# A ternary MLP's output product in f16 halves, with its weights made ternary in an earlier stage

### What is the reference?

```python
def _L1_ffn_ref(x, W1, b1, W2, b2):           # x: 4096 rows of 128; W1 512x128, W2 128x512
    def _ternary(w):
        scale = jnp.maximum(jnp.mean(jnp.abs(w)), 1e-08)
        w_t = jnp.clip(jnp.round(w / scale), -1.0, 1.0)
        return w + jax.lax.stop_gradient(w_t - w)
    h = jnp.einsum('bsd,fd->bsf', x, _ternary(W1)) + b1
    h = jax.nn.gelu(h, approximate=False)
    return jnp.einsum('bsf,df->bsd', h, _ternary(W2)) + b2

x = _layernorm(x + _L0_attn_ref(x, ...))      # stage_a
x = _layernorm(x + _L0_ffn_ref(x, ...))       # stage_b: attention, then 8 experts, 2 of them per row
x = _layernorm(x + _L1_attn_ref(x, ...))      # stage_c
x = _layernorm(x + _L1_ffn_ref(x, W1, b1, W2, b2))   # stage_d
```

### What was edited?

The ternary weights are made in `stage_b_routed`, and `stage_d` receives both as f16. The Gelu is evaluated twice per bank, into f32 and into f16; VectorE (banks 1 and 3) and GpSimd (banks 0 and 2) subtract the two into a low half. The output product and the bias run in f16, high half and low half. The loops are unrolled, rows are read from `x_all` without a DMA to a buffer, and SyncE issues the stores.

```diff
 # stage_b_routed, TensorE: after the counts of the last segment, before the experts
+            pe.wait_ge(total_ready, 1)
+            pe.wait_ge(consts_set, B2_ZERO)
+            nc.tensor.matmul(ps_row[:, COL:COL + 2], ones[:, :], total[:, :], start=True, stop=True)\
+              .then_inc(sum_ready, 1)
 # stage_b_routed, VectorE
+            def ternary():
+                dve.wait_ge(sum_ready, 1)
+                nc.vector.tensor_scalar(scale[:, :], ps_row[:, COL:COL + 2], 1.0 / (4 * D * D), 1e-8, ALU.mult, ALU.max)
+                dve.drain()
+                nc.vector.reciprocal(rscale[:, :], scale[:, :])
+                dve.drain()
+                for j in range(2):
+                    src = w[f"D_W{j + 1}"][:, :]
+                    nc.vector.tensor_scalar(tern[:, :], src, rscale[:, j:j + 1], None, ALU.mult)
+                    dve.drain()
+                    nc.vector.tensor_scalar(tern[:, :], tern[:, :], MAGIC, None, ALU.add)
+                    dve.drain()
+                    nc.vector.tensor_scalar(tern[:, :], tern[:, :], -MAGIC, None, ALU.add)
+                    dve.drain()
+                    nc.vector.tensor_scalar(tern[:, :], tern[:, :], -1.0, 1.0, ALU.max, ALU.min)
+                    dve.drain()
+                    nc.vector.tensor_tensor(tern[:, :], tern[:, :], src, ALU.subtract)
+                    dve.drain()
+                    nc.vector.tensor_tensor(w[f"D_t{j + 1}"][:, :], src, tern[:, :], ALU.add).then_inc(w["D_made"], 1)
+                    dve.drain()
...
             b2_low()
+            for j in range(2):
+                last = nc.vector.tensor_reduce(total[:, j:j + 1], w[f"D_W{j + 1}"][:, :], AX_X, ALU.add,
+                                               apply_absolute_value=True)
+            last.then_inc(total_ready, 1)
             for q in range(QS, 2 * QS):
                 y_low(q)
             choose(1)
             place(1)
             table(1)
             weights(1)
+            ternary()
             lower(0)
 # stage_d
+    BY_POOL = (0, 2)
+    def lower(eng, nc_eng, i, j, ready):
+        eng.wait_ge(h_ready, i * C + j + 1)
+        nc_eng.tensor_tensor(hl[:, i % 2, j, :], hf[:, i % 2, j, :], hh[:, i % 2, j, :], ALU.subtract)\
+            .then_inc(ready, 1)
 # stage_d, SyncE: the loads of x_in are gone
+            for i in range(TURNS):
+                sp.wait_ge(final_ready, i + 1)
+                sp.dma_start(out_rows[i * BANK:(i + 1) * BANK, :].rearrange("(t p) d -> p t d", p=P),
+                             final[:, i % 2, :, :]).then_inc(stored[i % 2], 16)
 # stage_d, GpSimd
+            for j in BY_POOL:
+                lower(pool, nc.gpsimd, 0, j, low_pool)
+            for i in range(TURNS):
+                if i + 1 < TURNS:
+                    for j in BY_POOL:
+                        lower(pool, nc.gpsimd, i + 1, j, low_pool)
+                power(i)
 # stage_d, TensorE, outputs(i)
-                pe.wait_ge(h_ready, i * C + C)
+                pe.wait_ge(low_pool, (i + 1) * len(BY_POOL))
+                pe.wait_ge(low_dve, (i + 1) * (C - len(BY_POOL)))
                 for t in range(TM):
+                    s = slice(t * P, (t + 1) * P)
                     for j in range(C):
-                        nc.tensor.matmul(ps_out[p][:, t, :], h[:, p, j, t * P:(t + 1) * P], wt2[:, j * P:(j + 1) * P],
-                                         start=(j == 0), stop=False)
-                    last = nc.tensor.matmul(ps_out[p][:, t, :], ones_row[:, :], w["D_b2"][:, :],
-                                            start=False, stop=True)
+                        cols = wt2[:, j * P:(j + 1) * P]
+                        nc.tensor.matmul(ps_out[p][:, t, :], hh[:, p, j, s], cols, start=(j == 0), stop=False)
+                        nc.tensor.matmul(ps_out[p][:, t, :], hl[:, p, j, s], cols, start=False, stop=False)
+                    nc.tensor.matmul(ps_out[p][:, t, :], ones_h[:, :], b2h[:, :], start=False, stop=False)
+                    last = nc.tensor.matmul(ps_out[p][:, t, :], ones_h[:, :], b2l[:, :], start=False, stop=True)
 # stage_d, ScalarE, gelu(i)
-                    nc.scalar.activation(h[:, p, j, :], ps_h[j][:, :], ACT.Gelu, bias=w["D_b1"][:, j:j + 1])\
-                        .then_inc(h_ready, 1)
+                    nc.scalar.activation(hf[:, p, j, :], ps_h[j][:, :], ACT.Gelu, bias=w["D_b1"][:, j:j + 1])
+                    nc.scalar.activation(hh[:, p, j, :], ps_h[j][:, :], ACT.Gelu, bias=w["D_b1"][:, j:j + 1])\
+                        .then_inc(h_ready, 1)
 # stage_d, ScalarE, order
+            x_hi(0)
+            nc.scalar.copy(b2h[:, :], w["D_b2"][:, :]).then_inc(bias_step, 1)
+            x_hi(1)
+            gelu(0)
+            for i in range(TURNS):
+                if i + 1 < TURNS:
+                    gelu(i + 1)
+                if i + 2 < TURNS:
+                    x_hi(i + 2)
 # stage_d, VectorE, order
+            x_lo(0)
+            dve.wait_ge(bias_step, 2)
+            nc.vector.tensor_tensor(b2l[:, :], w["D_b2"][:, :], b2h[:, :], ALU.subtract).then_inc(bias_step, 1)
+            x_lo(1)
+            low(0)                      # lower() of the banks that GpSimd doesn't take
+            for i in range(TURNS):
+                if i + 1 < TURNS:
+                    low(i + 1)
+                if i + 2 < TURNS:
+                    x_lo(i + 2)
+                finish(i)
```

More of the change, by code:

```diff
@@ L1183, in stage_b_routed @@
     eight = c.sb("m_eight", [2 * E * C, P], F16)
+    ones = c.sb("m_ones", [P, P])
+    total = c.sb("m_total", [P, 2])
+    scale = c.sb("m_scale", [P, 2])
+    rscale = c.sb("m_rscale", [P, 2])
+    tern = c.sb("m_tern", [P, BANK])
     xT = c.sb("m_xT", [P, PB, 2, 2 * P], F16)
@@ L1215, in stage_b_routed @@
     xy_step = c.sem("m_xy_step")
+    total_ready = c.sem("m_total_ready")
+    sum_ready = c.sem("m_sum_ready")
     def pair_of(u):
@@ L1280, in _ @@
                                     base=0, pattern=[[0, E], [1, ST]], channel_multiplier=0).then_inc(consts_set, 1)
+            nc.gpsimd.memset(ones[:, :], 1.0)
             nc.gpsimd.memset(b2s[:, :, :], 0.0).then_inc(consts_set, 1)
@@ L1629, in finish_step @@
                     fin_normalise(nc, dve, fin, x_all, g, 1, 0, Q)
+            def ternary():
[18 more added lines that the diff above has]
+                    dve.drain()
+            dve.wait_ge(w["D_ready"], W_D)
             for q in range(QS):
@@ L2200, in stage_d @@
     C = 4
-    MAGIC = 1.5 * 2.0 ** 23
-    x_in = c.sb("d_x_in", [P, 2, TM, D])
+    BY_POOL = (0, 2)
     xTh = c.sb("d_xTh", [P, 2, BANK], F16)
     xTl = c.sb("d_xTl", [P, 2, BANK], F16)
-    h = c.sb("d_h", [P, 2, C, BANK])
+    hf = c.sb("d_hf", [P, 2, C, BANK])
+    hh = c.sb("d_hh", [P, 2, C, BANK], F16)
+    hl = c.sb("d_hl", [P, 2, C, BANK], F16)
     rows = c.sb("d_rows", [P, TM, D])
@@ L2211, in stage_d @@
     rstd = c.sb("d_rstd", [P, TM])
[L2212 to L2218, removed]
+    ones_h = c.sb("d_ones_h", [1, P], F16)
+    b2h = c.sb("d_b2h", [1, D], F16)
+    b2l = c.sb("d_b2l", [1, D], F16)
+    wt1, wt2 = w["D_t1"], w["D_t2"]
     ps_x = c.ps("d_ps_x", [P, BANK])
@@ L2221, in stage_d @@
     ps_out = [c.ps(f"d_ps_out{j}", [P, TM, D]) for j in range(2)]
-    ps_sum = c.ps("d_ps_sum", [P, 2])
-    x_in_ready = [c.sem(f"d_x_in_ready{j}") for j in range(2)]
     x_turned = c.sem("d_x_turned")
@@ L2227, in stage_d @@
     xTl_ready = c.sem("d_xTl_ready")
[L2228 to L2232, removed]
+    bias_step = c.sem("d_bias_step")
     h_made = c.sem("d_h_made")
     h_ready = c.sem("d_h_ready")
+    low_dve = c.sem("d_low_dve")
+    low_pool = c.sem("d_low_pool")
     out_ready = c.sem("d_out_ready")
@@ L2255, in _, with power @@
         def _(sp):
[L2256 to L2265, removed]
+            out_rows = out.rearrange("b n d -> (b n) d")
+            for i in range(TURNS):
+                sp.wait_ge(final_ready, i + 1)
+                sp.dma_start(out_rows[i * BANK:(i + 1) * BANK, :].rearrange("(t p) d -> p t d", p=P),
+                             final[:, i % 2, :, :]).then_inc(stored[i % 2], 16)
         @block.gpsimd
         def _(pool):
[L2269 to L2278, removed]
+            def power(i):
+                pool.wait_ge(var_ready, i + 1)
+                nc.gpsimd.tensor_tensor(rstd[:, :], mv[:, :, 1], mhalf[:, 0:TM], ALU.pow).then_inc(rstd_ready, 1)
+            nc.gpsimd.memset(ones_h[:, :], 1.0).then_inc(bias_step, 1)
+            for j in BY_POOL:
[5 more added lines that the diff above has]
+                power(i)
         @block.tensor
@@ L2282, in _, with turn_x, hidden @@
             pe.wait_ge(consts_ready, CONSTS)
[L2283 to L2289, removed]
+            def turn_x(i):
+                if i > 0:
                     pe.wait_ge(xTl_ready, i)
                 for t in range(TM):
-                    rows = x_all[:, i * TM + t, :] if here else x_in[:, p, t, :]
```

(92 more changed lines are left out.)

### What does the profiler show before the change?

How to read it: one execution, slowest core, us unless ns; L and a number is a source line. 1 busy time by engine, 2 the same in 40 slices (tenths; PEclk the granted TensorE clock), 3 DMA queues, 4 the chain that set the end, 5 groups by cost and what they waited for, 6 DMA issues and landing times. The chain is left out here.

```text
span 1565.8 us, 39102 instructions
## 1 busy us (share of the span) xinstructions
PE 1280.0 (82%) x13563; PEld 904.7 (58%) x13563; DVE 1134.0 (72%) x2916; ACT 901.9 (58%) x1858; POOL 750.9 (48%) x1002
## 2 busy tenths in 40 slices
PE   6999999967888888642999867877888898998697
PEld 3777777753444444341666535655666666766565
DVE  4888888854666666471445756999989999999644
ACT  5777777724556566320222235777777787887442
POOL 0344433342444444468724625666666656565312
PEclk9999999986999999755999988999999999999889
DMA  6344444233000000001423310000000000000011
GB/s 189 62 89 87 87 87 87 54 61 135 8 7 10 7 7 0 2 19 50 112 59 84 81 33 13 10 18 9 15 11 12 5 9 5 5 0 2 15 48 34
DMA packets 122258, 63.73 MB, mean 41 GB/s; under 512 B 92947, under 2 KB 114196, under 8 KB 122134
## 3 DMA queue, kind: packets, MB, share of 16 engines
q1 hardware_dynamic: 114102, 40.16, 11.2%
q0 software_dynamic: 6464, 16.79, 3.8%
q10 hardware_dynamic: 1568, 5.11, 0.8%
HBM read 18.38 MB, written 16.52 MB: 22 GB/s over the span
## 5 line engine op out<-in xcount | busy, mean ns | idle before, releaser
L217 POOL TENSOR_TENSOR a_onhl<-a_on,a_onhl 128x384 f16<-128x384 f32 (+1 forms) x96 | 90.2, 944 | 210.8 <-ACT a_onhl L392 210.7
L1787 POOL TENSOR_TENSOR c_ogl<-c_og,c_ogh 128x256 f16<-128x256 f32 x128 | 90.9, 710 | 182.7 <-ACT c_ogh L2032 182.7
L915 ACT ACTIVATE b_probs<-b_ps_st 128x384 f32<-128x384 f32 x256 | 112.2, 493 | 57.7 <-PE b_ps_st L800 54.2
L1797 POOL TENSOR_SCALAR_AFFINE_SELECT c_sc<-c_sc 128x1024 f16<-128x1024 f16 x128 | 145.3, 1135 | 0.0
L2094 DVE SCALAR_TENSOR_TENSOR c_sc<-c_ps_sc,c_sc 128x384 f16<-128x384 f32 x256 | 129.9, 548 | 18.7 <-ACT c_sc L2017 18.4
L2017 ACT ACTIVATE c_sc<-c_ps_sc 128x384 f16<-128x384 f32 x256 | 112.9, 500 | 52.7 <-PE c_ps_sc L1899 52.3
L1479 ACT ACTIVATE m_hh<-m_ps_h 128x512 f16<-128x512 f32 x78 | 46.6, 597 | 166.8 <-PE m_ps_h L1390 164.2
L1897 PE MATMUL c_ps_sc<-c_qT,c_kT 64*128 64x256 f32 x512 | 92.5, 432 | 42.8 <-DVE c_sc L2094 42.1
L1607 DVE SCALAR_TENSOR_TENSOR m_hl<-m_ps_h,m_hh 128x512 f16<-128x512 f32 x78 | 53.9, 691 | 101.2 <-ACT m_hh L1479 99.7
L975 DVE TENSOR_REDUCE b_negmax<-b_ps_sc 128x4 f16<-128x512 f32 (+1 forms) x128 | 116.8, 958 | 11.1 <-PE b_ps_sc L779 11.1
L1914 PE MATMUL c_ps_att<-c_vh,c_sc 128*128 128x65 f16 x1536 | 94.0, 196 | 32.3 <-POOL c_sc L1797 30.3
(11 more groups left out here) (329 smaller groups left out, 4598.2 us busy)
## 6 DMA issues: line engine op xcount, KB each, us to landing
moe_rows<-b_zeros ACTq DMA_DIRECT2D x2, 2496.0 KB, 11.9
moe_out<-fin_tiles SPq DMA_DIRECT2D x78, 64.0 KB
a_piece<-in_L_ffn_W_dram POOLq DMA_DIRECT2D x8, 512.0 KB, 5.8
a_x_in<-in_L_attn_x_dram SPq DMA_DIRECT2D x16, 128.0 KB, 5.5
out_dram<-d_final POOLq DMA_DIRECT2D x8, 256.0 KB, 2.7
b_x_in<-x_all SPq DMA_DIRECT2D x14, 128.0 KB, 2.0
c_x_in<-x_all SPq DMA_DIRECT2D x14, 128.0 KB, 2.0
a_piece<-in_L_attn_w_qkv_dram POOLq DMA_DIRECT2D x3, 512.0 KB, 5.7
```

The source lines that it names most:

```text
L217: nc.gpsimd.tensor_tensor(onhl[:, p, t, 1, m0 * P:m1 * P], on[:, n % 2, 0:(m1 - m0) * P], onhl[:, p, t, 0, m0 * P:m1 * P], ALU.subtract).t ...
L915: nc.scalar.activation(probs[:, g % 2, hh, :], ps_st[hh % 2][:, 0:SC], ACT.Exp, scale=EXP_SCALE)\
L1787: nc.gpsimd.tensor_tensor(ogl[:, p, :, at], og[:, m % 2, :, :], ogh[:, p, :, at], ALU.subtract)\
L1797: nc.gpsimd.affine_select(out=diag, in_=diag, compare_op=ALU.is_ge, fill=0.0, base=0, pattern=[[0, 4], [0, 2], [1, P]], channel_multiplier ...
```

### What were the times without the change?

| | |
|---|---|
| median of three | 1558.73 us (1558.1 to 1566.39) |
| the profiled execution's own time, its span | 1567.48 us, 1565.8 us |
| PE, PEld, DVE busy | 82%, 58%, 72% |
| ACT, POOL busy | 58%, 48% |
| mean granted TensorE clock | 0.923 |
| stage_d in the profile | 1483.4 us to 1565.8 us |

### What happened to the run time?

Run time stayed within half a per cent, down by 0.4%.

The kernel after takes 1557.52 us (median of 20 runs, 1552.7 to 1561.92), the kernel before 1563.1 us (median of 20, 1558.1 to 1569.16; its first three had given 1558.73). The ratio is 0.996, 95% interval 0.9948 to 0.9972: about 6 us faster, and outside the predicted 1543 to 1555 us. A change within 0.5% had been given a chance of 0.26. The profiled execution spans 1556.7 us.

A forecast was written before the change was run, and what follows sets the result against it. TensorE bounded stage_d at 8.08 us a turn; ScalarE's loop of 6.9 to 7.2 us was to take over. Stage, store and routing summed to about 10 us less, less about 0.5 for clock: 1549 us, range 1543 to 1555.

The forecast's parts named there:

- The step that failed: In a turn of stage_d, VectorE was to need about 6.4 us, just below ScalarE's loop of 6.9 to 7.2 us.
- ScalarE's loop of 6.9 to 7.2 us: In stage_d, eight Gelus (4.85 us), row split (0.6), VectorE's low half (0.7) and a hidden bank (0.43) were to bound a turn.
- The rival, the lower clock: In stage_d, TensorE at 1.2 GHz makes 4.4 us 8.8, a turn 8.8, the end about 1562 us; no separate chance given.
- The f16 product on TensorE: In stage_d, 40 output products of about 0.055 us were to take 2.2 us, TensorE's work about 4.4 us a turn.
- The start: At stage_d's start, the first Gelu was to move from 1490.90 to near 1489.2 us, after second row split and table load.
- The step that ternary weights made in the routing cost little: In the routing, 6.9 us of ternary steps were to fit into VectorE's 31.47 us idle before the first expert's low half.
- The sums ahead of them: In the routing, 1.3 us of sums ahead of the second segment might cost up to 1 us.
- The end: At stage_d's end, last rows were to be ready near 1551.3 us instead of 1561.4; SyncE's store might save 1 us more.

### Why was the prediction wrong?

**The main cause.** The kernel became 0.4% faster (ratio 0.996, 0.9948 to 0.9972), about 6 us where 10 were forecast, because a turn of the last stage takes 8.1 us after the change as before it. TensorE no longer sets it; VectorE does, and VectorE is held up by GpSimd: in a turn VectorE idles only for the 1.1 to 1.2 us of GpSimd's power (the reciprocal root of the variance). TensorE waits up to 2.8 us a turn for VectorE. GpSimd makes two of the four low halves by subtractions of 128x512 (1.16 us each) and starts them when its power is done, which is when VectorE starts to normalise. The four normalises take 2.7 to 2.9 us in place of 1.11. With GpSimd's subtractions left out the normalises took 1.11 us, the turn 6.82 us and the stage 67.3 us in place of 74.8. With the same subtractions started after the normalises these took 1.11 us again and the stage 70.4 us. So the contention cost about 7.5 us of the stage.

**The step that failed.** "VectorE needs about 6.4 us and stays just below." The prediction put VectorE's work at 6.4 us a turn and GpSimd's new subtractions beside it at no cost. The 6.4 us fits durations of the kernel before, in which GpSimd had no such subtractions. The work was sized rightly: a turn of 8.10 us with its normalises at 1.11 instead of 2.81 us would be 6.4, and with GpSimd's subtractions left out VectorE's turn was 6.82 us with 0.34 of waiting for ScalarE in it. But the 1.11 us of the normalises measured 2.7 to 2.9 beside the new GpSimd work, and that makes the turn 8.1. The change puts new GpSimd work beside VectorE; the sum had to ask what that does to VectorE's own rows.

The Trainium skill has this rule, in "SBUF — State Buffer", section "Who interferes with whom": VectorE and GpSimd share a pair of SBUF ports, held exclusively for a whole instruction; a `tensor_scalar` in a two-port mode contends with GpSimd, a `tensor_tensor` with two SBUF inputs does so with a GpSimd operation that reads SBUF. The traces agree. A normalise of 0.34 us took 1.10 us and ended about when the GpSimd subtraction beside it did, and with GpSimd's subtractions moved behind the normalises, a VectorE subtraction of two SBUF operands took 1.22 us in place of 0.69. The traces show who waited and for how long, not the ports or the mode of an instruction; that it is these ports is the skill's explanation.

**ScalarE's loop of 6.9 to 7.2 us** (eight Gelus, the split of the next rows into f16 halves by ScalarE and VectorE, one hidden bank) measured 6.82 us, seen only once GpSimd's subtractions were gone. It was right but for one link: VectorE began the low half of the rows 0.16 us after ScalarE's split had ended, because its subtraction for the fourth hidden bank stood before it. The eight Gelus took 4.6 us, not 4.85.

**The rival, the lower clock,** (TensorE, with waits in each turn, falls to 1.2 GHz and sets a turn of 8.8 us) came about in part, at 0.83 of full over 40 us of turns, where the kernel before had 1.00. It did not set the turn: two turns that follow each other took 8.01 us at a clock of 0.62 and 8.09 us at 1.00. With GpSimd's subtractions left out the clock was 1.00 in the turns.

**The f16 product on TensorE** was undersized. At the full clock 128 rows take 0.77 us, not 0.55, so 3.1 us a turn and not 2.2. That cost nothing here: VectorE's residual add never waited for TensorE in the turns.

**The start.** The first Gelu was forecast 4.4 us after the first row split, where it had been 6.15; it came after 4.4. The first residual add came 3.0 us sooner. The step that ternary weights made in the routing cost little held: VectorE did the ternary steps in an idle stretch, 22.77 us of which remained, though they took 7.7 us there and not 6.9. The sums ahead of them, given up to 1 us, cost nothing that the trace shows: from the start of VectorE's last operation before them to the start of the first expert's low half it was 47.11 us before the change and 47.15 after. The four test kernels that share this routing reach the last stage's first split at 1484.2 to 1485.2 us, the kernel before at 1484.75. That the profiled execution after the change reached it at 1481.9 is therefore scatter of code that all these kernels share, not a gain.

**The end.** The store from SyncE was to save 1 us. From the end of the last normalise to the end of the span it was 4.4 us and is 2.8, so the end is 1.6 shorter. The same 2.8 us stand in all test kernels; none put the store alone back to GpSimd.

**Where the gain did come from.** With the output product alone put back to f32, the stage took 76.2 us: start and end carry 4.85 of the 6.25 us, and the f16 product, the largest part of the change, 1.4. That is the 1.4 us by which the last interval between residual adds is shorter. With GpSimd's subtractions left out, and nothing else, the stage is 13.75 us shorter than before the change, more than the 11 us that the prediction gave to stage and store: the first two turns of Gelus took 9.4 us, not 9.9, a turn 6.82, not about 7.1, and the end gave 1.6 us, not 1. The contention took 7.5 of the 13.75 us.

**The level.** The prediction subtracted from 1558.7 us, the median of three runs; twenty runs gave 1563.1. Of the 8.5 us between 1549 and 1557.5, 4.4 come from that base and about 4 from the gain: 10 us off 1563.1 would have been 1553. From the base of 1563.1 the same range would have held 1557.5, and that would have been luck, with the turn at 8.1 us where about 7.1 was forecast.

### What carries over to other kernels?

When work moves to GpSimd beside a busy VectorE, add to VectorE's turn what it loses, not only what it does: here the normalises and subtractions with all their large operands in SBUF that started during a GpSimd subtraction of 1.16 us waited for its end, and those that read PSUM did not. Ask which instruction releases both engines; where it is the same one (here the power), they collide every time, and starting GpSimd's part after VectorE's normalises took 4.4 us off the stage. Removing a bound pays only down to the next one, so size that next one under the new load.

### What was not expected of the hardware?

- GpSimd's subtraction kept its 1.16 us while VectorE's normalises waited. With GpSimd's subtractions moved behind the normalises, they met VectorE's own, and the one that started second waited, GpSimd's too (1.66 us).
- VectorE's turn got shorter with more work: with all four low halves on VectorE, two subtractions more (1.2 us) and no contention, a turn took 7.60 us in place of 8.1.
- The two bias products of one row each make a small gap. From the timeline of the kernel after, the end of one group of 128 rows:

```profile
1510.07 0.22 PE L2342 MATMUL d_ps_out<-D_t,d_hl 128*128 128x128 f16 x1
1510.22 0.23 PE L2343 MATMUL d_ps_out<-d_b2h,d_ones_h 1*128 1x128 f16 x1
1510.29 0.21 PE L2344 MATMUL d_ps_out<-d_b2l,d_ones_h 1*128 1x128 f16 x1
1510.44 0.23 PE L2341 MATMUL d_ps_out<-D_t,d_hh 128*128 128x128 f16 x1
```

The products of full height start 0.055 us apart; into the one-row products and out of them it is 0.15 us. From the last full product of one group to the first of the next it is 0.37 us (1510.07 to 1510.44), so the two bias products add 0.31 us per 128 rows, where two more steps of 0.055 us would be 0.11.
